# Two of eight groups' low halves on POOL instead of one, in an attention with split float16 exponentials

## The chip, the cores and the metric

The kernel runs on one core of a Trainium2 chip. The metric is the device time of one execution in microseconds (us), lower being better. The engines are TensorE (PE, with its weight loads PEld), VectorE (DVE), ScalarE (ACT), GpSimd (POOL) and SyncE (SP), which issues most transfers here.

## The reference

A graph layer over 3,327 nodes with 256 features: attention with 8 heads of 64, masked by an adjacency matrix, then a mixture of 8 experts of which each node takes two. The change lies in the attention:

```python
x = x + gnn(layernorm(x), adj, Wks, Wqs, Wvs, Wo)
x = x + ffn(layernorm(x), ...)

def gnn(x, adj, Wks, Wqs, Wvs, Wo):
    adj = maximum(adj, eye)
    atts = einsum('hqk,hmk->hqm', queries, keys) / key_dim ** 0.5
    atts = softmax(atts - 1e16 * (1 - adj), axis=-1)
    return einsum('hqm,hmk,hko->qo', atts, values, Wo)
```

## The kernel before, in words

The kernel has three stages one after the other: `project` (normalise, make queries, keys and values), `attend` and `mix` (output projection, router, experts). Nodes are padded to 26 tiles of 128. Numbers that need more than float16 are split into a high half, `HI`, the value rounded to float16, and a low half, `LO`, what that rounding left.

`attend` goes over 13 chunks of 256 queries, and in each over the 8 heads: 104 steps. Two heads make one turn of a loop (`over_pairs`). A step has 8 groups of key tiles (`GROUPS`: 4, 3, 3, 3, 3, 3, 3, 4 tiles), counted from 0, and each group goes through four hands:

- TensorE makes the scores (`score`, L712 to L714): keys on the partitions, three products a tile, the last of which adds the mask.
- ScalarE makes the exponentials twice (`exponents`): in float32 into `prob` (L641) and in float16 into `prob_hl` HI (L643), which is the high half.
- VectorE or POOL subtracts the two, `prob - prob_hl[HI]`, into `prob_hl` LO: the low half (`low_half`, L555 on VectorE, L508 on POOL). `POOL_GROUPS` says whose it is, and `DVE_GROUPS` is the rest.
- TensorE weighs the values with both halves (`weigh`, L728 and L730).

`prob`, `prob_hl` and the scores have two buffers each, taken in turn by even and odd groups. `wait_low_half` makes TensorE wait for the low half before it weighs a group, and ScalarE before it overwrites `prob` two groups on.

Beside this, the row maxima of the next steps are made: TensorE fills one of two `ring` buffers with a block of scores that has queries on the partitions (`max_block`, L691), and VectorE adds the mask and takes the maximum (`block_max`, L542). A step has 14 such blocks, 0 to 13, and `WITH_GROUP` says beside which group which blocks stand: blocks 5 and 6 with turn 1, 7 and 8 with turn 2, 9 and 10 with turn 3, 11 and 12 with turn 4. A block may be filled once the block two before it has been read. VectorE keeps the order of the program: the blocks of a turn, then the low half of that turn's group, if it is its own. TensorE's order in turn g is the blocks, the scores of group g + 1, the weighing of group g - 1. When all 14 are there, the maxima are negated and TensorE turns them to a row (`row_turn`, L699), which ScalarE copies (L633).

ScalarE also turns the next chunk's adjacency into a mask, in two pieces a step (`mask_piece`, L626), one behind group 1's exponentials and one behind group 3's. The diagonal of a new mask is raised by VectorE (`raise_diagonal`, L564, one 128 by 128 block, from `mend`) before blocks 0 and 7 and, for the turned mask, twice before block 13. The blocks run ahead of the step by one or two steps, so blocks 5 to 13 of a new chunk's first head fall into the last step of the chunk before.

POOL makes the low halves of `POOL_GROUPS`, and at the end of a step it adds the two halves of the step's output (L519) and multiplies it with the inverse of the sum (L522).

Of the kernel before, what the change touches and what calls it, by code (L numbers as in the profile page):

```python
# [71 lines left out]
WITH_GROUP = {6: (2, range(0, 1)), 7: (2, range(1, 3)), 8: (2, range(3, 5)), 1: (1, range(5, 7)),  # L72
              2: (1, range(7, 9)), 3: (1, range(9, 11)), 4: (1, range(11, 13)), 5: (1, range(13, 14))}
assert 2 * MAXBLOCKS == 14
POOL_GROUPS = (3,)
DVE_GROUPS = tuple(g for g in range(NG) if g not in POOL_GROUPS)
RING = 2 * MAXBLOCKS + 2
assert RING % 2 == 0
# [287 lines left out]
def attend(nc, adj, adj_t, eye, q_dram, K, K2, V, spare, att_dram):  # L366


    with ExitStack() as ctx:
# [62 lines left out]
        def wait_low_half(eng, s, g):  # L432

            groups, done = (POOL_GROUPS, pool_lo_done) if g in POOL_GROUPS else (DVE_GROUPS, lo_done)
            eng.wait_ge(done, s * len(groups) + groups.index(g) + 3)
# [65 lines left out]
        def _(g):  # L501
# [3 lines left out]
            def low_half(s, group):  # L505
                cols, i = GROUPS[group] * C, group % 2
                g.wait_ge(probs_done, s * NG + group + 3)
                g.tensor_tensor(prob_hl[:, i, LO, 0:cols], prob[:, i, 0:cols], prob_hl[:, i, HI, 0:cols],  # L508
                                ALU.subtract).then_inc(pool_lo_done, 1)

            def pair_of_steps(step, c, pair, parity, nxt, last):
                for u in range(2):
                    s = step + u
                    for group in POOL_GROUPS:
                        low_half(s, group)
# [941 lines left out]
```

## Time and profile before

| | |
|---|---|
| time, median of 3 runs | 2,538.96 us (2,538.34 to 2,539.85) |
| the profiled execution | 2,542.73 us |
| its span | 2,541.1 us |
| busy, share of the span: TensorE, VectorE, ScalarE, POOL | 86%, 77%, 70%, 22% |
| mean granted clock of TensorE | 0.945 |

The span goes from the first instruction to the last; the 1.6 us between it and the time lie around it. Shares are means over all three stages, so a stage has to be looked at by itself. A matmul's end is modelled, and matmuls overlap: from one matmul's start to the next one's is what it costs.

### The profile page before, as it was taken

Reading aid. Unit: us, or ns where it says so; the run is one execution under the profiler, and the core shown is the slowest. Engines: PE = TensorE matmul, PEld = TensorE weight load, DVE = VectorE, ACT = ScalarE, POOL = GpSimd, SP = SyncE. Lnnn points to the kernel's source line nnn. Section 1 sums busy time; section 2 is a strip of 40 time slices with the busy share of each in tenths; the row PEclk is TensorE's granted clock in tenths of the full one; section 3 lists DMA queues with packets and bytes.
Section 4 is the critical chain, followed back from the end, with each engine's and each line's share of the span. In section 5 each row is a group of like instructions: output and inputs, shape, how many; then the busy total and the mean of one; then the engine's idle time right before and its main releaser. Section 6 shows DMA issues by size and latency. Waiting matters only on the chain. (4 is left out here: it accounts for less than half of the span.)

```text
span 2541.1 us, 76920 instructions
## 1 busy us (share of the span) xinstructions
PE 2182.7 (86%) x23837; PEld 1755.5 (69%) x23838; DVE 1961.4 (77%) x4517; ACT 1775.0 (70%) x2572; POOL 571.1 (22%) x510
## 2 busy tenths in 40 slices
PE   3959999999999999999999999999999955438884
PEld 2627777777777777777777777777777744327663
DVE  4638899889998899889998899889899848553332
ACT  2448888888887888788887888788887733314331
POOL 2001111111111111111111111111111148017885
PEclk9979999999999999999999999999999978569897
DMA  5762322333222332233232322232231153516664
GB/s 140 172 180 67 91 78 76 82 87 85 78 83 77 91 80 74 78 91 85 75 85 78 89 74 81 78 91 82 73 90 34 26 200 138 160 42 105 108 106 62
DMA packets 189577, 233.51 MB, mean 92 GB/s; under 512 B 78160, under 2 KB 147792, under 8 KB 189136
## 3 DMA queue, kind: packets, MB, share of 16 engines
q1 hardware_dynamic: 174032, 204.88, 30.1%
q0 software_dynamic: 15360, 26.22, 5.3%
q8 instruction: 108, 1.77, 0.3%
q14 instruction: 77, 0.63, 0.1%
HBM read 134.31 MB, written 29.88 MB: 65 GB/s over the span
## 5 line engine op out<-in xcount | busy, mean ns | idle before, releaser
L641 ACT ACTIVATE prob<-scores 128x768 f32<-128x768 f32 (+1 forms) x832 | 725.7, 872 | 164.4 <-PE scores L714 140.8
L555 DVE TENSOR_TENSOR prob_hl<-prob,prob_hl 128x768 f16<-128x768 f32 (+1 forms) x728 | 751.1, 1032 | 9.5 <-ACT prob_hl L643 9.4
L712 PE MATMUL scores<-Q,K 128*128 (+1 forms) x2704 | 741.7, 274 | 14.6 <-issue 4.8
L713 PE MATMUL scores<-Q,K 128*128 128x256 f16 x2704 | 740.1, 274 | 0.0
L643 ACT ACTIVATE prob_hl<-scores 128x768 f16<-128x768 f32 (+1 forms) x832 | 727.6, 874 | 2.1 <-PE outp L730 2.1
L542 DVE CUSTOM_DVE_ANT_0 ring<-ring,mask 128x512 f32<-128x512 f32 (+1 forms) x784 | 498.9, 672 | 136.3 <-PE ring L691 127.5
L728 PE MATMUL outp<-V,prob_hl 128*128 (+1 forms) x5408 | 588.3, 222 | 2.5 <-DVE prob_hl L555 2.1
L691 PE MATMUL ring<-K,Q 128*128 (+2 forms) x1456 | 492.0, 371 | 93.9 <-DVE blockmax L542 46.0
L730 PE MATMUL outp<-V,prob_hl 128*128 (+1 forms) x5408 | 566.4, 194 | 0.0
L728 PEld LDWEIGHTS outp<-V,prob_hl 128*128 128x128 f16 x5408 | 494.0, 98 | 14.4 <-DVE prob_hl L555 3.0
L730 PEld LDWEIGHTS outp<-V,prob_hl 128*128 128x128 f16 x5408 | 484.9, 99 | 20.3
L542 DVE CUSTOM_DVE_ANT_0 ring<-ring,spare 128x512 f32<-128x512 f32 (+1 forms) x672 | 427.4, 672 | 74.4 <-PE ring L691 66.5
L714 PE MATMUL scores<-mask,identb 128*128 128x256 bf16 x1456 | 399.9, 275 | 0.0
L712 PEld LDWEIGHTS scores<-Q,K 128*128 (+1 forms) x2704 | 264.3, 98 | 119.6 <-issue 52.7
L714 PE MATMUL scores<-spare,identb 128*128 128x256 bf16 x1248 | 340.2, 273 | 0.0
L519 POOL TENSOR_TENSOR out_sb<-out_sb 128x128 f32<-128x128 f32 x104 | 61.5, 591 | 1116.8 <-ACT out_sb L648 1116.8
L713 PEld LDWEIGHTS scores<-Q,K 128*128 128x128 f16 x2704 | 265.9, 98 | 43.0 <-issue 1.1
L691 PEld LDWEIGHTS ring<-K,Q 128*128 (+1 forms) x1456 | 131.4, 97 | 219.1 <-issue 116.0
L508 POOL TENSOR_TENSOR prob_hl<-prob,prob_hl 128x768 f16<-128x768 f32 x104 | 171.1, 1646 | 489.3 <-ACT prob_hl L643 489.3
L542 DVE DVE_READ_ACCUMULATOR2_ANT blockmax<- 128x1 f32 x1456 | 206.0, 142 | 0.0
L714 PEld LDWEIGHTS scores<-mask,identb 128*128 128x128 bf16 x1456 | 143.5, 99 | 17.7
L1269 ACT ACTIVATE hid<-hid_ps,be_sb 128x256 f32<-128x256 f32 x136 | 53.4, 475 | 137.8 <-PE hid_ps L1357 122.2
(174 smaller groups left out, 2082.3 us busy)
## 6 DMA issues: line engine op xcount, KB each, us to landing
K<-K SPq DMA_DIRECT2D x104, 416.0 KB, 3.9
stage<-in_adj SPq DMA_DIRECT2D x97, 416.0 KB, 3.3
stage<-in_adj_t SPq DMA_DIRECT2D x97, 416.0 KB, 4.1
stage<-in_we POOLq DMA_DIRECT2D x16, 512.0 KB, 5.0
q_dram<-qk SPq DMA_DIRECT2D x52, 128.0 KB, 2.4
K<-qk SPq DMA_DIRECT2D x52, 128.0 KB, 2.5
Q<-q_dram SPq DMA_DIRECT2D x104, 64.0 KB, 3.3
att_dram<-att SPq DMA_DIRECT2D x52, 128.0 KB, 2.2
```

What stands on the lines that cost most here:

```text
L508: g.tensor_tensor(prob_hl[:, i, LO, 0:cols], prob[:, i, 0:cols], prob_hl[:, i, HI, 0:cols], ALU.subtract).then_inc(pool_lo_done, 1)
L519: g.tensor_tensor(o[:, :, 0:DK], o[:, :, 0:DK], o[:, :, DK + 1:VW], ALU.add).then_inc(att_sum, 1)
L542: v.tensor_tensor_reduce(r, r, masks[parity][:, 0, bass.ds(tile * N + kb * MAXCOLS, cols)], 1.0, -3e38, ALU.add, ALU.max, blockmax[:, tile ...
L555: v.tensor_tensor(prob_hl[:, g % 2, LO, 0:cols], prob[:, g % 2, 0:cols], prob_hl[:, g % 2, HI, 0:cols], ALU.subtract).then_inc(lo_done, 1)
L641: a.activation(prob[:, g % 2, 0:cols], scores[:, g % 2, 0:cols], ACT.Exp)
L643: a.activation(prob_hl[:, g % 2, HI, 0:cols], scores[:, g % 2, 0:cols], ACT.Exp).then_inc(probs_done, 1)
L691: pe.matmul(ring[:, b % 2, 0:cols], Q[:, parity, h, tile * P:(tile + 1) * P], K[:, h, kb * MAXCOLS:kb * MAXCOLS + cols], start=True, stop= ...
L712: pe.matmul(o, K[:, h, t * P:(t + 1) * P], Q[:, parity, h, :], start=True, stop=False)
L713: pe.matmul(o, K2[:, u, t * P:(t + 1) * P], Q2[:, u, :], start=False, stop=False)
L714: last = pe.matmul(o, identb[:, :], masks[parity][:, 1, t * C:(t + 1) * C], start=False, stop=True)
L728: pe.matmul(outp[:, u, tile, 0:VW], prob_hl[:, g % 2, HI, at], V[:, t, h, :], start=(t == 0 and tile == 0), stop=False, skip_group_check=True)
L730: last = pe.matmul(outp[:, u, tile, 0:DK + 1], prob_hl[:, g % 2, LO, at], V[:, t, h, 0:DK + 1], start=False, stop=(t == TILES - 1), skip_g ...
```

## The change

POOL now makes the low halves of groups 1 and 3 (the second and the fourth), where it made group 3's only. VectorE makes the other six, where it made seven. The loops on POOL and VectorE, the counts in `wait_low_half` and the two semaphores (`lo_done`, `pool_lo_done`) follow from the two tuples; both POOL groups are odd, and so take the same buffer.

```diff
-POOL_GROUPS = (3,)
+POOL_GROUPS = (1, 3)
 DVE_GROUPS = tuple(g for g in range(NG) if g not in POOL_GROUPS)
```

## Rows read from the trace of the kernel before

**Rows 1.** Busy time by stretch: attention (us; PE, PEld, DVE, ACT, POOL, PEclk, DMA, GB/s).

```profile
214.00:2043.00 1829.00, 1746.13 (x20345) 1418.57 (x20344) 1623.84 (x3922) 1534.86 (x2143) 271.74 (x309) 0.99 0.29 78
```

**Rows 2.** Waits from 300 to 2050 us: total us, times, longest us.

```profile
PEld ring L691 <- DVE blockmax L542: 78.3, 208, 0.6
```

**Rows 3.** Instructions of line L508 (ns: min, median, max).

```profile
L508 POOL TENSOR_TENSOR prob_hl<-prob,prob_hl x104: 1639/1645/1652, 201.8 to 2034.1; 128x768 f16<-128x768 f32 x104
```

**Rows 4.** Timeline of one step by engine (start us, duration us, engine, line, operation).

```profile
1108.63 0.82 ACT L643 ACTIVATE prob_hl<-scores 128x768 f16<-128x768 f32 x1
1110.89 0.83 ACT L643 ACTIVATE prob_hl<-scores 128x768 f16<-128x768 f32 x1
...
1108.80 0.40 POOL L522 TENSOR_TENSOR att<-out_sb,inv 128x128 f32<-128x128 f32 x1
...
1111.75 0.96 DVE L555 TENSOR_TENSOR prob_hl<-prob,prob_hl 128x768 f16<-128x768 f32 x1
1113.24 0.73 DVE L542 CUSTOM_DVE_ANT_0 ring<-ring,mask 128x512 f32<-128x512 f32 x1
...
1109.47 0.59 PE L691 MATMUL ring<-K,Q 128*128 x2
1110.88 0.22 PE L728 MATMUL outp<-V,prob_hl 128*128 x1
1111.42 0.78 PE L691 MATMUL ring<-K,Q 128*128 x2
1113.55 0.38 PE L691 MATMUL ring<-K,Q 128*128 x1
1114.08 0.39 PE L691 MATMUL ring<-K,Q 128*128 x1 [0.15 <-DVE blockmax L542]
```

**Rows 5.** Timeline of the step behind it, ScalarE and TensorE.

```profile
1126.45 0.80 ACT L643 ACTIVATE prob_hl<-scores 128x768 f16<-128x768 f32 x1
...
1128.86 0.22 PE L728 MATMUL outp<-V,prob_hl 128*128 x1
1129.38 0.79 PE L691 MATMUL ring<-K,Q 128*128 x2
1131.51 0.78 PE L691 MATMUL ring<-K,Q 128*128 x2
```

**Rows 6.** Timeline of a chunk's last step, ScalarE and VectorE.

```profile
1178.39 0.82 ACT L643 ACTIVATE prob_hl<-scores 128x768 f16<-128x768 f32 x1
1179.09 1.00 ACT L626 ACTIVATE spare<-stage,lift 128x832 bf16<-128x832 f32 x1
...
1180.28 0.22 DVE L564 TENSOR_TENSOR spare<-spare,diag 128x128 bf16 x1
1180.73 0.70 DVE L542 CUSTOM_DVE_ANT_0 ring<-ring,spare 128x512 f32<-128x512 f32 x1 [0.23 <-DVE spare L564]
```

**Rows 7.** Timeline of the same step's start, VectorE and POOL; instructions of L519.

```profile
1177.22 1.22 DVE L555 TENSOR_TENSOR prob_hl<-prob,prob_hl 128x1024 f16<-128x1024 f32 x1
...
1177.97 0.74 POOL L519 TENSOR_TENSOR out_sb<-out_sb 128x128 f32<-128x128 f32 x1 [10.42 <-ACT out_sb L648]
...
L519 POOL TENSOR_TENSOR out_sb<-out_sb x104: 414/558/816, 214.5 to 2044.0; 128x128 f32<-128x128 f32 x104
```

**Rows 8.** Timeline of the last step, ScalarE, POOL, VectorE and TensorE.

```profile
2030.38 0.82 ACT L643 ACTIVATE prob_hl<-scores 128x768 f16<-128x768 f32 x1
2032.45 0.85 ACT L641 ACTIVATE prob<-scores 128x768 f32<-128x768 f32 x1
2033.15 0.86 ACT L643 ACTIVATE prob_hl<-scores 128x768 f16<-128x768 f32 x1
...
2034.09 1.65 POOL L508 TENSOR_TENSOR prob_hl<-prob,prob_hl 128x768 f16<-128x768 f32 x1 [3.06 <-ACT prob_hl L643]
...
2035.51 1.03 DVE L555 TENSOR_TENSOR prob_hl<-prob,prob_hl 128x768 f16<-128x768 f32 x1 [1.92 <-ACT prob_hl L643]
...
2035.79 0.23 PE L728 MATMUL outp<-V,prob_hl 128*128 128x129 f16 x1 [0.34 <-POOL prob_hl L508]
```

## The prediction, as put on record

> **What bounds the kernel now.** I read the busy times by stretch first, then the waits, then the timeline of single steps. Attention fills 1,829 of the 2,541 us, and in it TensorE is busy for 1,746 us, at 0.99 of its full clock [rows 1]. VectorE is busy for 1,624 us and POOL for 272. So TensorE paces the stage, VectorE is the next tightest, and POOL has room: the picture that makes moving work from VectorE to POOL look free. What such a move can bring is what TensorE now loses to VectorE, and the waits show it: before the maximum blocks (`max_block`, L691) the weight loads stood for 78.3 us, 208 times, because VectorE had not yet emptied the ring buffer [rows 2]. That is the pool from which a gain would have to come: two waits a step.
>
> I laid one step out in the timeline because a share says nothing about which wait ends last. In the step of rows 4 the first of these waits sits in the pair of blocks that starts at 1111.42: the pair takes 0.78 us, where the unhindered pair at 1109.47 takes 0.59, so 0.19 is waiting. The second sits ahead of the block at 1114.08: its predecessor started at 1113.55, an unhindered second block follows 0.21 later (0.59 less the 0.38 that one block takes), so it could have started at 1113.76 and stood 0.32 us. Its gate is the maximum that VectorE starts at 1113.24. Behind that stands VectorE's low half of group 2 at 1111.75. The reader is to see what that one waited for: ScalarE's high half of group 2 ended at 1110.89 + 0.83 = 1111.72, 0.03 before. VectorE wasn't late there. ScalarE was, which works back to back from the start of the step. A VectorE with less to do ahead of 1111.75 still starts this low half at 1111.75, and everything behind it keeps its time.
>
> **The change part by part.** It removes one subtraction of 0.96 us from VectorE in each of the 104 steps (as long as the one at 1111.75) and adds the same one to POOL, where such a subtraction took 1,639 to 1,652 ns in all 104 cases [rows 3]. No DMA moves. The semaphore counts move with it: TensorE and ScalarE now wait for POOL's count for group 1.
>
> *The ordinary step, 91 of the 104.* The high half of group 1 ends at 1108.63 + 0.82 = 1109.45. POOL is free (its last work ended at 1108.80 + 0.40 = 1109.20). It starts 0.08 after such an end: the last step shows 2033.15 + 0.86 = 2034.01 and a start at 2034.09 [rows 8]. So it works from 1109.53 to 1111.17. TensorE takes up a result of POOL 0.05 later (2034.09 + 1.65 = 2035.74, start at 2035.79 [rows 8]), at 1111.22, where it now starts group 1's weighing at 1110.88 [rows 4]: 0.34 late. The next pair of blocks gives back 0.19, since VectorE does blocks 7 and 8 up to 0.87 us sooner. The scores of group 4 are then 0.15 late. At the next gate TensorE arrives at 1113.91 instead of 1113.76, and still has to stand until 1114.08, as VectorE's maximum at 1113.24 hasn't moved. Cost of the step: 0, with 0.17 us to spare. The cover is that wait; without it the step would lose 0.15. ScalarE, which needs the same low half before it may overwrite the buffer, comes to that only behind group 2's high half, which ends at 1111.72, 0.55 after POOL's result. The other kind of ordinary step [rows 5]: 1126.45 + 0.80 + 0.08 + 1.645 + 0.05 = 1129.03 against 1128.86, so 0.17 late, less the 0.20 that the next pair no longer stands (0.79 against 0.59): nothing is left, and the 0.19 in the pair at 1131.51 stays as a margin. So the removed work is worth nothing here, and the longer work costs nothing.
>
> *The step in which VectorE raises the diagonal, 12 of the 104.* Once in each of the 13 chunks but the final one, beside that chunk's last step, `mend` (L566) must raise the next chunk's mask ahead of block 7. This is an operation of VectorE with both inputs in SBUF. It is issued at 1180.28 and takes 0.22 us; the maximum of block 7 starts at 1180.73, 0.23 us after its end [rows 6]. In this step POOL's new subtraction runs from 1178.39 + 0.82 + 0.08 = 1179.29 to 1180.94, right across it. What happens when such operations of the two engines meet is in rows 7 and 8. POOL's addition at 1177.97 ran for 0.74 us, to 1178.71, while VectorE's low half ran to 1178.44: it ended 0.27 after VectorE did, though its shortest instance is 0.41 [rows 7]. Its 104 instances spread from 414 to 816 ns. The other way round, VectorE's subtraction at 2035.51 was issued 0.23 before POOL's ended at 2035.74. It took 1.03 instead of 0.96, and ended 0.80 after POOL [rows 8]. So whichever comes second lets about 0.15 of its time pass (start-up) and does the rest behind the first. The raise would end at 1180.94 + 0.22 - 0.15 = 1181.01 instead of 1180.50: 0.51 late. If nothing held it up, the freed VectorE could bring it forward by 0.19 at most, since it needs the mask piece that ScalarE ends at 1179.09 + 1.00 = 1180.09 [rows 6].
>
> In this step VectorE has no slack behind the raise. Block 7, block 8, low half 2 (its high half long there), TensorE's pair of blocks and so on to the row maximum follow one another; nothing else in the step waits on anything that ends later, so the 0.51 goes through to the end of the step. 12 x 0.51 = 6.1 us. Bounds for this term: a gain of 12 x 0.19 = 2.3 us if the two operations run side by side, and 12 x 0.66 = 7.9 if the whole raise starts only at POOL's end (1180.94 + 0.22 = 1181.16). I take 0.51, as the row of VectorE behind POOL is the same pair of engines in the same order.
>
> The Trainium skill ("SBUF — State Buffer", section "Who interferes with whom") says that a VectorE instruction with two SBUF inputs and a GpSimd instruction that reads SBUF exclude each other for the whole instruction. Rows 7 and 8 agree, but for the start-up, which overlaps: by that rule's wording alone the raise would cost 0.66, and the total would be 1.8 us more.
>
> The same skill ("GPSIMD Engine Reference", section "3.1 Elementwise — side-by-side cycle accounting") puts an elementwise subtraction on GpSimd at 1.96 times VectorE's time. The trace has 1.645 us against 0.96, which is 1.71 times. By that ratio the new subtraction would take an estimated 1.88 us, 0.06 past the margin of 0.17, and the 91 steps would add some 6 us; the duration in the trace is what I use.
>
> *The last step.* Nothing runs beside it, so nothing covers the low half: the high half of group 1 ends at 2030.38 + 0.82 = 2031.20, and POOL at 2031.28 + 1.65 = 2032.93, while ScalarE now starts the exponentials that need it at 2032.45 [rows 8]. With a hand-over of 0.05 that is 0.5 us. Bounds 0 and 0.7, the difference of the two durations.
>
> Sum: 0 + 6.1 + 0.5 = 6.6 us. The profiled execution took 2,542.73 us (span 2,541.1 and 1.6 around it) and would take 2,549.3. It lies 3.8 above the median of the three runs, 2,538.96, so the median becomes 2,545.6, 0.26% more. No change, for a measurement of this kernel, is within 0.2%, or 5.1 us.
>
> **The rivals.**
> (a) *The raise isn't held up.* For it: the raise is a small operation on other tiles, and no row shows a raise beside POOL. Against it speak [rows 7, 8]. Then between the last step's 0.5 and that less 2.3 would stay, 2,537.2 to 2,539.5; I take 2,539, since VectorE needs some time from a piece's end to the raise.
> (b) *Ordinary steps slip as well.* If POOL's subtraction in its new place takes over 1.82 us, or its result reaches TensorE over 0.22 us late, the gate at 1114.08 no longer covers it. Each 0.1 past that costs 91 x 0.1 = 9.1 us: 2,555. Against: all 104 instances lie within 13 ns [rows 3], and they too have VectorE's maxima beside them (the one of the last step excepted).
> (c) *VectorE's relief is worth something (faster).* If low half 2 weren't held by ScalarE but could follow block 8 at once, both waits at the ring would go: 0.19 + 0.32 less the 0.34 lost before the weighing is 0.17 in the one kind, 0.20 + 0.19 - 0.17 = 0.22 in the other, about 0.2 x 91 = 18 us, so 2,546 - 18 = 2,528. It decides once the high half is done before block 8's maximum is. Against: 1111.72 and 1111.75 [rows 4] are too tight a fit to be chance, and ScalarE's work in the step isn't touched by the change.
>
> **How the numbers follow.** Forecast 0.66, with a range of its own from 2,543.5 (raise 0.35, last step 0.3) to 2,548 (0.66 and 0.7 with a little); (a) 0.16; (b) 0.09; (c) 0.05; anything unlisted 0.04, mostly slower. The range for 8 in 10 holds the forecast, (a) and the near end of (b): 2,538.5 to 2,550. Slower by over 0.2% is nine tenths of the forecast, (b) and half of the unlisted: 0.70. Within: the rest of the forecast, (a) and a little: 0.24. Faster: (c), and a trace: 0.06.
>
> **What would show it.** In the profile after, each step right or wrong: POOL's L508 has 208 instances of 1.65 us; VectorE's L555 has 104 fewer; the 12 raises in the last steps of the chunks take near 0.7 us instead of 0.22, and those steps are longer by 0.5; the other steps keep their length, with a new wait of TensorE for POOL ahead of L728 and a smaller one for VectorE ahead of L691. Raises of 0.22 would make it (a); L508 above 1.8 us or ordinary steps of another length (b) or (c).

## The result and the profile after

The changed kernel took 2,545.67 us (median of 9 runs, 2,544.76 to 2,548.41), the kernel before 2,539.53 on the same chips: 0.24% slower, ratio 1.0024 with a 95% interval of 1.0014 to 1.0035. The prediction was 2,545.6 in a range from 2,538.5 to 2,550.

The page and the busy times by stretch, as in [rows 1], show work moved and nothing gained: VectorE is busy for 77 us less in attention, POOL for 174 more, and TensorE for as long as before, in a stage that is 6 us longer (1,835 against 1,829).

```profile
PE 2182.9 (86%) x23837; PEld 1747.9 (69%) x23838; DVE 1885.6 (74%) x4413; ACT 1777.4 (70%) x2572; POOL 746.2 (29%) x614
```

```profile
214.00:2049.00 1835.00, 1746.75 (x20344) 1410.78 (x20341) 1546.73 (x3818) 1535.98 (x2142) 446.02 (x412) 1.00 0.29 78
```

The waits from 300 to 2060 us are the next view. The wait of [rows 2], TensorE's weight loads at the ring for VectorE's maxima, fell from 78.3 us to 51.3. In its place stand waits of the weighing for POOL, 25 us in 80 cases, where the kernel before had almost none.

```profile
PEld ring L691 <- DVE blockmax L542: 51.3, 153, 0.6
...
PE outp L728 <- POOL prob_hl L508: 13.5, 53, 0.6
PEld outp L728 <- POOL prob_hl L508: 11.5, 27, 0.8
```

The instructions of two lines (ns: minimum, median, maximum) show where time is lost. The raises (L564), 215 to 225 ns before, now go up to 755. And POOL's subtractions, [rows 3] before, have a maximum of 2,007 ns beside an unchanged median.

```profile
L564 DVE TENSOR_TENSOR mask<-mask,diag x28: 212/218/749, 160.6 to 1903.5; 128x128 bf16 x24, 128x128 bf16<-128x128 bf16 x4
L564 DVE TENSOR_TENSOR spare<-spare,diag x24: 215/218/755, 311.5 to 1762.5; 128x128 bf16 x24
```

```profile
L508 POOL TENSOR_TENSOR prob_hl<-prob,prob_hl x208: 1638/1647/2007, 197.3 to 2038.7; 128x768 f16<-128x768 f32 x104
```

The timeline of the same chunk's last step as in [rows 6], VectorE and POOL:

```profile
1181.02 0.47 DVE L542 CUSTOM_DVE_ANT_0 ring<-ring,spare 128x256 f32<-128x256 f32 x1
1181.41 0.14 DVE L542 DVE_READ_ACCUMULATOR2_ANT blockmax<- 128x1 f32 x1
1182.26 0.74 DVE L564 TENSOR_TENSOR spare<-spare,diag 128x128 bf16 x1 [0.72 <-ACT spare L626]
1183.24 0.70 DVE L542 CUSTOM_DVE_ANT_0 ring<-ring,spare 128x512 f32<-128x512 f32 x1 [0.23 <-DVE spare L564]
...
1184.50 0.95 DVE L555 TENSOR_TENSOR prob_hl<-prob,prob_hl 128x768 f16<-128x768 f32 x1
...
1181.29 1.64 POOL L508 TENSOR_TENSOR prob_hl<-prob,prob_hl 128x768 f16<-128x768 f32 x1
1184.96 2.00 POOL L508 TENSOR_TENSOR prob_hl<-prob,prob_hl 128x768 f16<-128x768 f32 x1 [2.04 <-ACT prob_hl L643]
```

VectorE is free from 1181.55 on and waits 0.72 us for ScalarE's piece. The raise is then issued at 1182.26, while POOL works until 1182.93, and ends at 1183.00, 0.07 behind POOL. It took 0.74 us instead of 0.22. Low half 2 is so late that POOL's next subtraction meets it in turn and takes 2.00 us.

The ordinary step of [rows 4], which now starts at 1109.52 instead of 1107.65. First three lines of before that [rows 4] doesn't have (the step's start, VectorE's maximum of block 11, TensorE's block 0), then the kernel after:

```profile
1107.65 0.39 ACT L648 ACTIVATE out_sb<-outp 128x258 f32<-128x258 f32 x1 [0.61 <-PE outp L730]
...
1114.08 0.70 DVE L542 CUSTOM_DVE_ANT_0 ring<-ring,mask 128x512 f32<-128x512 f32 x1
...
1118.91 0.38 PE L691 MATMUL ring<-K,Q 128*128 x1
```

```profile
1109.52 0.39 ACT L648 ACTIVATE out_sb<-outp 128x258 f32<-128x258 f32 x1 [0.61 <-PE outp L730]
...
1111.38 1.64 POOL L508 TENSOR_TENSOR prob_hl<-prob,prob_hl 128x768 f16<-128x768 f32 x1 [0.32 <-ACT prob_hl L643]
...
1113.62 0.96 DVE L555 TENSOR_TENSOR prob_hl<-prob,prob_hl 128x768 f16<-128x768 f32 x1 [0.35 <-ACT prob_hl L643]
...
1116.18 0.70 DVE L542 CUSTOM_DVE_ANT_0 ring<-ring,mask 128x512 f32<-128x512 f32 x1 [0.29 <-PE ring L691]
...
1113.17 0.23 PE L728 MATMUL outp<-V,prob_hl 128*128 x1 [0.26 <-POOL prob_hl L508]
1113.71 0.59 PE L691 MATMUL ring<-K,Q 128*128 x2
1115.66 0.68 PE L691 MATMUL ring<-K,Q 128*128 x2
...
1120.88 0.38 PE L691 MATMUL ring<-K,Q 128*128 x1
```

VectorE's low half 2 starts 4.10 us into the step, to the hundredth where it did before (1111.75 less 1107.65), now with an idle of 0.35 ahead of it that ScalarE ends. The pair of blocks at 1113.71 takes 0.59, so its wait is gone; the weighing before it stood for POOL instead. The starts of the steps' copies (L648), 104 in each trace, cut the two profiled executions into steps, each from one copy to the next, counted from 0 as the kernel does. They differ like this (us; differences taken before rounding):

| steps | before | after | |
|---|---|---|---|
| 12 with the raise before block 7 | 213.7 | 219.8 | +6.1 |
| 78 ordinary ones | 1,364.6 | 1,367.7 | +3.1 |
| the 8 beside the final chunk, the last of them +0.5 | 135.0 | 136.0 | +1.0 |
| 5 in which TensorE pauses for some 4 us where its loop starts again | 116.4 | 111.8 | -4.6 |
| ahead of the first copy, behind the last | 711.5 | 708.6 | -2.8 |

### The profile page after: what moved, and what is told of

It is laid out like the page before. It is cut to its first block and busy times, and to the rows that moved or that the text cites. A ratio compares the mean times of both kernels' runs of the same rounds, so it can differ in the third digit from the quotient of the medians.

```text
span 2543.8 us, 76920 instructions
## 1 busy us (share of the span) xinstructions
PE 2182.9 (86%) x23837; PEld 1747.9 (69%) x23838; DVE 1885.6 (74%) x4413; ACT 1777.4 (70%) x2572; POOL 746.2 (29%) x614
## 5 line engine op out<-in xcount | busy, mean ns | idle before, releaser
L555 DVE TENSOR_TENSOR prob_hl<-prob,prob_hl 128x768 f16<-128x768 f32 (+1 forms) x624 | 651.2, 1044 | 35.9 <-ACT prob_hl L643 35.1
L691 PE MATMUL ring<-K,Q 128*128 (+2 forms) x1456 | 469.9, 370 | 82.9 <-DVE blockmax L542 39.5
L508 POOL TENSOR_TENSOR prob_hl<-prob,prob_hl 128x768 f16<-128x768 f32 x208 | 346.6, 1667 | 314.6 <-ACT prob_hl L643 313.3
L519 POOL TENSOR_TENSOR out_sb<-out_sb 128x128 f32<-128x128 f32 x104 | 62.0, 597 | 1121.2 <-ACT out_sb L648 1121.2
```

Source lines behind the costliest of these rows:

```text
L555: v.tensor_tensor(prob_hl[:, g % 2, LO, 0:cols], prob[:, g % 2, 0:cols], prob_hl[:, g % 2, HI, 0:cols], ALU.subtract).then_inc(lo_done, 1)
L691: pe.matmul(ring[:, b % 2, 0:cols], Q[:, parity, h, tile * P:(tile + 1) * P], K[:, h, kb * MAXCOLS:kb * MAXCOLS + cols], start=True, stop= ...
```

## The experiments

All times are medians; each run stands beside runs of the kernel before on its chip (2,538.7 us for the first four, 2,539.7 for the others).

**Is it the two engines' inputs that exclude each other?** Three kernels change only the raise ahead of block 7, and a fourth leaves it and takes POOL's new work away from beside it.

```diff
 # e1 (on the changed kernel) and e2 (on the kernel before); corner, made beside
 # diag from its last column, is left out here
-raise_diagonal(masks[parity][:, 0, bass.ds(N + (c * 2 + 1) * P, P)])
+m = masks[parity][:, 0, bass.ds(N + (c * 2 + 1) * P + P - 1, 1)]
+v.tensor_scalar(m, m, corner[:, 0:1], None, ALU.max).then_inc(diag_done, 1)
 # e3 (on the changed kernel)
-raise_diagonal(masks[parity][:, 0, bass.ds(N + (c * 2 + 1) * P, P)])
+m = masks[parity][:, 0, bass.ds(N + (c * 2 + 1) * P + P - 1, 1)]
+v.tensor_tensor(m, m, diag[:, P - 1:P], ALU.max).then_inc(diag_done, 1)
```

Expected of e1, the changed kernel with a scalar operand:

> The changed kernel, but the raise ahead of block 7 touches one column only (128 x 1 instead of 128 x 128) and takes its second operand as one scalar a partition, so that it has one tensor input in SBUF; the rest of that diagonal is left unraised (these inputs have ones there already). Theory A (VectorE's raise and POOL's new subtraction exclude each other, 12 x 0.51 us): the raise takes about 0.1 us and isn't held up, the 12 steps are back at 17.5 to 17.8 us from 18.3, and the time is 6 to 8 us below the changed kernel's 2545.7, about 2538.5. Theory B (the loss is POOL's longer subtraction, spread over all steps): the 12 steps lose no more than the others, and the time stays within 1.5 us of 2545. Theory C (the raise is late for VectorE's order or the mask piece, whatever its inputs): the raise still ends 0.5 us late.

Expected of e2, the kernel before with the same:

> The kernel before with the same one-column raise with one tensor input ahead of block 7, as the base for the run above. A shorter raise lets VectorE go on at most 0.2 us sooner in 12 steps: 0 to 2.4 us below 2539.5. Theory A: the changed kernel with this raise lies within 3 us of this one, against 6.1 between the two kernels with the full raise. Theory B: the distance stays 5 to 6 us.

Expected of e3, the changed kernel with two tensors of one column:

> The changed kernel with the same one-column raise (the rest of that diagonal left unraised), but with two tensor inputs in SBUF. Same shape, place and order as the one with a scalar. Theory A: it is held up behind POOL's subtraction all the same, ends about 0.4 to 0.5 us late, and the time is 2544 to 2546. A theory in which the size of the raise matters (contention by bytes): it costs a hundredth of the full raise, and the time is that of the scalar form, about 2538.5.

Measured: e1 2,539.1 us (ratio 1.0002, 0.9993 to 1.0010), e2 2,534.1 (0.9984, 0.9975 to 0.9993), e3 2,546.7 (1.0034, 1.0021 to 1.0047). The instructions of the raise's line in e1 and in e3:

```profile
L577 DVE TENSOR_SCALAR mask<-mask,corner x7: 210/217/219, 182.1 to 1890.4; - x6, 128x1 bf16<-128x1 bf16 x1
L577 DVE TENSOR_SCALAR spare<-spare,corner x6: 216/216/217, 320.9 to 1749.7; - x6
```

```profile
L575 DVE TENSOR_TENSOR mask<-mask,diag x7: 156/685/689, 182.3 to 1896.5; 128x1 bf16 x6, 128x1 bf16<-128x1 bf16 x1
L575 DVE TENSOR_TENSOR spare<-spare,diag x6: 682/684/693, 321.0 to 1755.6; 128x1 bf16 x6
```

The one column with two tensor inputs takes 0.16 us where nothing of POOL's is beside it (the first, ahead of the steps) and 0.68 in every one of the 12 steps. With a scalar in place of the second tensor it takes 0.21 to 0.22, ahead of the steps as beside POOL, which is at work just the same. Shape, place and order are those of e3, so size and order are out. The two forms are also different instructions, and VectorE's maxima bear on that: they read two tensors too, but only one of them in SBUF (`ring` lies in PSUM), and the 196 of 512 columns that fall wholly into a subtraction of POOL's in the changed kernel take 0.69 to 0.73 us, the others 0.67 to 0.73. So theory A stands: it's the second SBUF tensor. The Trainium skill ("SBUF — State Buffer", section "Who interferes with whom") says that a VectorE instruction with at most one SBUF input, outside its two-port modes, doesn't contend with GpSimd; the raise of e1 and the maxima agree with it, though no run here shows in which mode e1's raise ran.

Three forecasts failed here. e3 came 0.7 us above its range. e2 came 4.5 us below the kernel before, not 0 to 2.4. In the profiles its 78 ordinary steps take 1,359.6 us instead of 1,364.6, and all of the difference lies in 24 of them, at four places of the loop where VectorE starts late in the kernel before and not in e2 (told at the end). And e1 lies 5.0 us above e2, not 3 or less. The 12 steps aren't in it (213.4 and 213.6 us in all). The ordinary ones are, with 1,369.0 and 1,359.6: one late start of VectorE that e1 has and e2 hasn't is worth some 2 us of it, and the rest is a loss in ordinary steps that the next experiments explain.

The fourth run leaves the raise whole, and in these 12 steps VectorE keeps group 1:

```diff
 # POOL
-low_half(s, group)
+if not (group == 1 and u == 1 and isinstance(pair, int) and not last):
+    low_half(s, group)
 # VectorE
-if g in DVE_GROUPS:
+if g in DVE_GROUPS or (g == 1 and u == 1 and isinstance(pair, int) and not last):
     low_half(s, g)   # counts on pool_lo_done where g is POOL's
```

> The changed kernel, but in the 12 steps in which the diagonal is raised ahead of block 7 VectorE makes the low half of group 1 as before; in the other 92 POOL makes it. Theory A: the 12 steps are back at 17.8 us, and the time is 6.1 us below the changed kernel's, about 2539.6; what is left above the kernel before is the ordinary steps' share and the last step's 0.5. Theory B: one step in eight goes back, so an eighth of 6 us, 2545.

Measured 2,540.1 us (1.0009, 0.9999 to 1.0019), and the 12 steps take 213.7 us again, as before. Taking one step in eight back took back nearly the whole difference, so theory B, by which the raise costs no more than any other step, falls. It doesn't follow that the ordinary steps lose nothing.

**Why is VectorE's relief worth nothing?** Two theories: ScalarE holds low half 2 (D), or POOL's late result eats what the relief gives (E, F). One kernel makes POOL's subtraction short, one moves ScalarE's mask pieces out of the way, on each of the two kernels, and one does both.

```diff
 # e5, e8: POOL leaves out the third tile of group 1 (clearing its buffer once at the start
 # is left out here)
-cols, i = GROUPS[group] * C, group % 2
+cols, i = (GROUPS[group] - (group == 1)) * C, group % 2
 # e6 (before), e7 (changed), e8: the mask pieces
-if g in (1, 3) and not last:
-    mask_piece(s + H, pair * 2 + u, 1 - parity, g // 2)
+turns = (1, 3) if u == 1 and isinstance(pair, int) else (3, 5)
+if g in turns and not last:
+    mask_piece(s + H, pair * 2 + u, 1 - parity, turns.index(g))
```

> The changed kernel, but POOL subtracts only the first two of group 1's three tiles (512 of 768 columns, about 1.1 us instead of 1.65); the third tile's low half is left out, so its stale values are weighed. POOL's result then comes before TensorE asks for it, while VectorE keeps its full relief of 0.96 us a step. Theory D (the relief is worth nothing, since ScalarE's high half holds low half 2): the ordinary steps take as long as before, the raise is nearly free (POOL ends about when it is issued), and the time is 2537 to 2541. Theory E (the relief is worth something, and POOL's late result ate it): two waits at the ring go, 0.2 us in each of some 80 steps, and the time is about 2523.

> The kernel before, with ScalarE's two mask pieces moved behind groups 3 and 5 (from 1 and 3) in all steps but the one with the raise ahead of block 7. ScalarE then ends group 2's high half about 0.87 us sooner, as in the final chunk, where there are no pieces and those steps take 17.27 to 17.63 against 17.34 to 17.7 elsewhere. Theory D: low half 2 is now held by VectorE's own blocks; a gain of 0 to 0.1 us a step, 2531 to 2540. It is the base for the two runs below.

> The changed kernel with the same moved mask pieces. ScalarE no longer holds low half 2. Theory D alone: with that hold gone VectorE's relief should be worth 0.1 to 0.2 us in some 80 steps, and this run comes 2 to 10 us below the one without the change but for the raise's 6 us, so level or faster. Theory F (POOL's late result is a second hold: the weighing of group 1 waits for it, 0.34 to 0.42 us a step): no gain, and it stays 8 to 15 us above the run before it, as the final chunk's steps suggest, which lost 0.03 to 0.25 us each with the change.

> Both: the changed kernel with the moved mask pieces and POOL's subtraction of group 1 cut to two of three tiles (the third tile's low half is left out). Both holds are gone. Theories D and F together: now the relief shows, 0.15 to 0.3 us in some 80 steps, 12 to 24 us below the kernel before with moved pieces. If the relief is worth nothing for a third reason (TensorE has no waits left that VectorE causes), it lies within 4 us of that kernel.

| kernel | time (us) | ratio to before, 95% interval |
|---|---|---|
| e5, short subtraction | 2,530.4 | 0.9963 (0.9950 to 0.9976) |
| e6, kernel before, pieces moved | 2,534.3 | 0.9974 (0.9965 to 0.9983) |
| e7, changed kernel, pieces moved | 2,546.7 | 1.0026 (1.0016 to 1.0037) |
| e8, short subtraction and pieces moved | 2,510.6 | 0.9886 (0.9872 to 0.9901) |

e7 lies 12.5 us above e6, inside the 8 to 15 of theory F: with ScalarE's hold gone there is still no gain, since the weighing waits for POOL, and so does ScalarE, which needs the same result before it may overwrite `prob` (e7's waits from 300 to 2030 us):

```profile
ACT prob L641 <- POOL prob_hl L508: 17.9, 51, 0.4
...
PE outp L729 <- POOL prob_hl L508: 12.5, 50, 0.3
PEld outp L729 <- POOL prob_hl L508: 10.2, 25, 0.5
```

e8 lies 23.7 below e6, inside the 12 to 24 of D and F together. Some 5 us of it aren't the relief's: e6 has VectorE's late starts at the four places, e8 hasn't. In the 54 ordinary steps outside these places e8 is 10.4 us shorter than e6, 0.19 each, and e7 is 7.6 longer, 0.14 each. So both holds are real. Either one alone is enough to make the relief worthless, and only with both out of the way is it worth some 0.7%. e5 hit neither forecast: 9 us below the kernel before, where D said 0 and E 16. In its steps like that of [rows 4] the scores of group 5 start 6.65 us into the step, as in both kernels, so the ring path is where D has it. Beside e2, which has no late starts either, e5's ordinary steps take 1,357.9 us against 1,359.6, near D's 0; 1.4 more come back in the 8 steps beside the final chunk, where no mask piece holds ScalarE.

**A version in which POOL is in time.** With the pieces moved, group 2's high half ends early enough for POOL. Two kernels give POOL groups 2 and 3, with and without the move, and leave nothing out. A third shares group 1 between the engines.

```diff
 # e9 (pieces moved), e10 (pieces in place)
-POOL_GROUPS = (3,)
+POOL_GROUPS = (2, 3)
 # e11: pieces moved, POOL_GROUPS = (1, 3); group 1: tiles 0, 1 on POOL, tile 2 on VectorE,
 # and TensorE and ScalarE wait for both (code left out here)
```

> The kernel before with moved mask pieces, and POOL makes the low halves of groups 2 and 3 (VectorE keeps group 1). Group 2's high half then ends near 3.2 us into the step and its weighing starts near 5.4, so POOL's 1.65 us with 0.08 before and 0.14 behind it (1.87) fits; no raise falls beside it. VectorE's blocks 9 and 10 follow block 8 at once. If the relief pays where POOL is in time (theories D and F), the wait ahead of block 12 goes, 0.2 to 0.3 us in some 80 steps against the run with moved pieces alone: 2510 to 2522. If only group 1's relief pays, it stays at 2534 or above.

> The same two groups on POOL with the mask pieces where they were. Group 2's high half now ends near 4.07 and POOL's result comes at 5.94, where TensorE asks for it at 5.36: 0.58 us late, of which the vanished wait ahead of block 12 gives back 0.32. About 0.25 us in each of some 80 steps: 2555 to 2565. A theory in which VectorE's busy time counts, wherever the work is taken away, has it below 2539.5.

> The changed kernel with moved mask pieces, and group 1's low half shared: POOL subtracts the first two tiles, VectorE the third (nothing is left out). Both operations have two SBUF inputs and are issued together; by the lock one waits for the other, VectorE first: 0.42 us, then POOL's 1.1 less 0.15, so that the result comes about 0.1 us after TensorE asks for it. Expected 2515 to 2530, above the run that left the third tile out (2510.6) and below the one with moved pieces alone (2534). Without the lock the two run side by side and it comes out at 2511 to 2515.

Measured: e9 2,525.9 us (0.9951, 0.9936 to 0.9966), e10 2,566.9 (1.0105, 1.0090 to 1.0120), e11 2,551.3 (1.0044, 1.0030 to 1.0057). The same edit of the groups costs 1% where POOL's result comes late (e10, 2 us above its range; from 300 to 2050 us its weighing waits for POOL for 30.8 us, in 85 cases) and nothing where it is there when TensorE asks for it (e9: 1.3 us, in 3). That the relief pays there isn't shown. e9 lies 8 us below e6, not 12 to 24, and its 78 ordinary steps are 5.5 us shorter; but 5.3 of these lie in the 24 steps at the four places, where e6 has VectorE's late starts and e9 hasn't, and 0.2 in the other 54. One of these, step 20, in e6 and then in e9 (its start, VectorE's maximum of block 11, the row turn):

```profile
549.80 0.39 ACT L648 ACTIVATE out_sb<-outp 128x258 f32<-128x258 f32 x1 [0.64 <-PE outp L731]
...
556.69 0.70 DVE L542 CUSTOM_DVE_ANT_0 ring<-ring,mask 128x512 f32<-128x512 f32 x1 [0.27 <-PE ring L692]
...
559.86 0.28 PE L700 MATMUL ring<-ident,neg 128*128 128x128 f16 x2
```

```profile
550.77 0.39 ACT L648 ACTIVATE out_sb<-outp 128x258 f32<-128x258 f32 x1 [0.64 <-PE outp L731]
...
557.67 0.70 DVE L542 CUSTOM_DVE_ANT_0 ring<-ring,mask 128x512 f32<-128x512 f32 x1 [0.72 <-PE ring L692]
...
560.84 0.28 PE L700 MATMUL ring<-ident,neg 128*128 128x128 f16 x2
```

Block 11 is the first of turn 4, and TensorE sends it out no sooner for a VectorE that is free: its maximum starts 6.89 us into the step in e6 and 6.90 in e9, where VectorE now idles 0.72 for it, and the row turn follows at 10.06 and 10.07. e9 beats both kernels of this study all the same.

e11 failed: I had VectorE first and POOL behind it. VectorE's tile took 0.42 to 0.43 us in 60 of the 104 steps, in which it came first, and 0.76 to 1.43 in the other 44. POOL's two tiles and VectorE's one, both by shape, from 300 to 2050 us:

```profile
L509 POOL TENSOR_TENSOR prob_hl<-prob,prob_hl 128x512 f16<-128x512 f32 x98 | 127.3, 1299 | 51.8 <-ACT prob_hl L645 51.0
...
L557 DVE TENSOR_TENSOR prob_hl<-prob,prob_hl 128x256 f16<-128x256 f32 x98 | 79.3, 809 | 0.9 <-ACT prob_hl L645 0.9
```

And the timeline of a step in which POOL came first:

```profile
1132.02 1.40 DVE L557 TENSOR_TENSOR prob_hl<-prob,prob_hl 128x256 f16<-128x256 f32 x1
...
1131.99 1.15 POOL L509 TENSOR_TENSOR prob_hl<-prob,prob_hl 128x512 f16<-128x512 f32 x1 [0.68 <-ACT prob_hl L645]
```

VectorE's tile, 0.42 us where it comes first, was issued 0.03 behind POOL and ended at 1133.42, 0.28 after POOL. What the two engines share here is done one part after the other, and VectorE's next maxima stand behind it.

## Why the prediction was right, point by point

- *The raise, 12 x 0.51 = 6.1 us.* Right in place, mechanism and size: the raise takes 0.74 instead of 0.22, and the 12 steps together went from 213.7 to 219.8. The scalar form (e1) and VectorE keeping group 1 there (e4) each remove it, and the two-tensor form of one column (e3) doesn't. Start-up overlaps as [rows 7, 8] had it: the raise ended 0.07 after POOL, where 0.22 less 0.15 gives 0.07.
- *The last step, 0.5 us.* Right: 14.11 to 14.62 us, from the last copy but one to the last.
- *The ordinary step, 0.* Wrong, by some 8 us. The named gate held: in the steps like that of [rows 4] the scores of group 5 start at 6.65 us into the step against 6.66. But the sentence "everything behind it keeps its time" was too wide. POOL's result reaches TensorE 0.15 after its end, not 0.05 (1111.38 + 1.64 = 1113.02 against 1113.17), so the weighing is 0.42 late. Block 11 has no gate of its own and goes out at 1115.66, 6.14 us into the step where it was 5.90 (1113.55 less 1107.65). The wait ahead of block 12 covers TensorE, but not VectorE: its maximum of block 11 stands for TensorE (0.29 at 1116.18) and starts 0.23 late, low half 4 and the row maximum come later, and TensorE's block 0 behind the row turn is 0.10 late (11.36 us into the step against 11.26). Beside e2, which has no late starts of VectorE, the 78 steps take 1,367.7 us against 1,359.6: 8.1 more, 0.10 each. With POOL's subtraction short (e5) they take 1,357.9, so it is the late result that costs. The kernel before shows only +3.1, because it loses 5.0 to e2 at the four places, for a reason that I hadn't seen (below).
- *What the medians show of it.* By these steps the changed kernel should be 10.2 us slower; the medians differ by 6.1, with an interval from 3.6 to 8.9. The pauses of TensorE in five steps took 116.4 us in the trace of before and 111.8 in that of after, but 111.3 and 113.2 in two others with VectorE's group 1 (e6, e2), so that they scatter by as much. Whether a part of these 4 us belongs to the change stays open. That the total came out within 0.1 us of the forecast is luck: the raise and the last step were right, but a loss of 8 us that the sum put at 0 nearly cancels with late starts and pauses that it didn't know of.
- *Rival (a)* fell with the raises of 0.74. *Rival (b)* holds in its outcome, ordinary steps that slip by 0.10 each, but not by its conditions: the subtraction kept its 1.65, and the hand-over of 0.15 lies under its 0.22. The late starts of the kernel before hid most of its price. *Rival (c)*, that the relief is worth 18 us once VectorE may run on, was refused for one reason, ScalarE's hold; e7 and e8 show that there were two, and that behind both the worth is of that size (23.7 us, less some 5 for the late starts).

## What to carry to other kernels

Ask of work that moves to an idle engine not how busy the engines are but when its result is wanted: POOL's 1.65 us in place of 0.96 was a loss for group 1 and, with room made for it, none for group 2. Look in the destination's new time slot for operations of VectorE with two SBUF tensors, however small: one of a single column waited half a microsecond, in series with everything behind it. And before counting relief as gain, find what the relieved instruction waits for next; here it was ScalarE, 0.03 us behind. Compare step by step, too, and with more than one base: the kernel before with one other raise (e2) was 5 us faster, as much as the effect that was measured.

## What the runs showed of the hardware

- A wait that stands on TensorE's weight load is released 0.05 us after POOL's end, as in [rows 8] and in the step with the raise (1181.29 + 1.64 = 1182.93, matmul at 1182.98). In the ordinary steps it took 0.15; there the trace has the wait on a register operation of TensorE's queue ahead of the load.
- VectorE starts on a block at different times after the same wait, by the place of the step in the loop. In the second step of every second chunk, the kernel before has TensorE's block 0 at 1083.40 and VectorE's maximum 0.90 later, the changed kernel 0.53 later (1085.64, 1086.17):

```profile
1083.40 0.38 PE L691 MATMUL ring<-K,Q 128*128 x1
...
1084.30 0.70 DVE L542 CUSTOM_DVE_ANT_0 ring<-ring,mask 128x512 f32<-128x512 f32 x1 [1.69 <-PE ring L691]
```

```profile
1085.64 0.38 PE L691 MATMUL ring<-K,Q 128*128 x1
...
1086.17 0.70 DVE L542 CUSTOM_DVE_ANT_0 ring<-ring,mask 128x512 f32<-128x512 f32 x1 [1.37 <-PE ring L691]
```

  It returns in every pass of the loop over two chunks (16 steps), is 0.64 in two other steps of a pass before the change (counted from 0 in the pass these are steps 1, 3 and 5) and 0.53 in all three after it. In step 14 of the pass the kernel before starts the maximum of block 13 at 9.02 us into the step, e2 at 8.74. These are the four places of the text. e2, which keeps VectorE's work and changes one raise, has the first of them at 17.40 us against 17.79 in the kernel before, so the amount of work isn't the cause. Kernels with the same VectorE program have the same starts at block 0: late ones in the kernel before and e6, none in the changed kernel, e5, e7 and e8. e1 has a single late one, 0.89, in step 14. The cause may be where an instruction lies in VectorE's program; this wasn't tried.
- The exclusion holds in both directions, but for some 0.15 us at the start of the second operation. The raise of one column, 0.16 us alone, became 0.68 and ended 0.02 behind POOL in all 12 steps; the full raise, 0.22 alone, ended 0.07 to 0.08 behind it; and POOL's 1.65 became 2.00, ending 1.50 behind VectorE.
